# Residual sums as transposes that open the accumulation, and routed experts in pairs of half tiles of 256 rows

## The edit

It does two things. In the third stage, the residual summands `x2` and `x1`, which were added by an fp32 product with the identity at the end of the accumulation, come first as a transpose that opens it. In the fourth stage a slot's 512 rows are two half tiles of 256 rows, each with an expert of its own: 136 half tiles in 34 rounds. Up products, Gelu and the bias sum come in halves; DVE stages two experts into a slot, now ahead of the weighting product; PE waits for the bias sum of the round before in place of the weighting product; the rows of a slot come in two DMAs; the tables that place the tiles have 136 columns in place of 72.

```diff
-TILES = (TOP * TOKENS + EXPERTS * (TILE - 1)) // TILE
-TILES += TILES % 2
+HALF = TILE // 2
+HALVES = (TOP * TOKENS + EXPERTS * (HALF - 1)) // HALF
+HALVES += -HALVES % (2 * SLOTS)
+ROUNDS = HALVES // (2 * SLOTS)
...
+                    for h in range(2):
+                        at_row = sp.value_load(tile_at[0:1, bass.ds(j * (2 * SLOTS) + (2 * s + h), 1)], min_val=0, max_val=EXPERTS * REGION)
+                        if h == 0:
+                            sp.wait_ge(rises("m_ids", s), read)
+                        sp.dma_start(routed[:, s, h * (SUB // 2):(h + 1) * (SUB // 2), :], routed_dram[bass.ds(at_row, HALF), :].rearrange(
+                            "(a p) d -> p a d", p=P)).then_inc(sem("m_rows_in", s), 16)
...
-                then(V.tensor_tensor(ge, tile_no.unsqueeze(2).to_broadcast([P, TILES, EXPERTS]),
-                                     upto.unsqueeze(1).to_broadcast([P, TILES, EXPERTS]), ALU.is_ge))
+                then(V.tensor_tensor(ge, tile_no.unsqueeze(2).to_broadcast([P, HALVES, EXPERTS]),
+                                     upto.unsqueeze(1).to_broadcast([P, HALVES, EXPERTS]), ALU.is_ge))
...
+            def stage(s, chosen_two):
+
+                for h, e in enumerate(chosen_two):
+                    V.tensor_copy(tile(s, 5 + 3 * h), up_w[:, bass.ds(e + 1, 1), :].rearrange("p a f -> p (a f)"))
+                    V.tensor_copy(tile(s, 7 + 3 * h)[:, 0:FC], up_b[:, bass.ds(e + 1, 1), :].rearrange("p a f -> p (a f)"))
+                    V.tensor_copy(tile(s, 7 + 3 * h)[:, P:2 * P], down_b[:, bass.ds(e, 1), :].rearrange("p a d -> p (a d)"))
+                    V.tensor_copy(expert_now[:, s, 2 * h:2 * h + 2], expert_no[:, 0, bass.ds(e, 1)].to_broadcast([P, 2]))
+                    last = V.tensor_copy(tile(s, 6 + 3 * h), down_w[:, bass.ds(e + 1, 1), :, :].rearrange("p a c d -> p (a c d)"))
+                last.then_inc(sem("m_staged", s), 1)
...
                     dve.wait_ge(*at("m_down_psum", s, n))
-                    V.tensor_tensor(squares(tile(s, 3)), squares(bank(s, 1)),
-                                    tile(s, 7)[:, P:2 * P].unsqueeze(1).to_broadcast([P, SUB, P]), ALU.add).then_inc(sem("m_biased", s), 1)
+                    for h in range(2):
+                        last = V.tensor_tensor(squares(tile(s, 3))[:, 2 * h:2 * h + 2, :], squares(bank(s, 1))[:, 2 * h:2 * h + 2, :],
+                                               tile(s, 7 + 3 * h)[:, P:2 * P].unsqueeze(1).to_broadcast([P, 2, P]), ALU.add)
+                    last.then_inc(sem("m_biased", s), 1)
                     dve.wait_ge(sem("m_biased", s), n)
+                    if more:
+                        stage(s, next_two)
                     V.tensor_tensor(squares(tile(s, 11)), squares(tile(s, 3)),
                                     row_weight[:, s, 3, :].unsqueeze(2).to_broadcast([P, SUB, P]), ALU.mult).then_inc(sem("m_y", s), 1)
-                    if more:
-                        stage(s, n * SLOTS + s)
...
-                        A.activation(tile(s, 12 + c), bank(s, (1 + c) % 4), ACT.Gelu, bias=tile(s, 7)[:, c:c + 1]).then_inc(rises(f"m_h{c}", s), 1)
+                        for h in range(2):
+                            cols = slice(h * HALF, (h + 1) * HALF)
+                            last = A.activation(tile(s, 12 + c)[:, cols], bank(s, (1 + c) % 4)[:, cols], ACT.Gelu, bias=tile(s, 7 + 3 * h)[:, c:c + 1])
+                        last.then_inc(rises(f"m_h{c}", s), 1)
...
                     for b in range(WIDE):
+                        T.matmul(squares(psum[:, 4, :])[:, b, :], squares(mid_columns)[:, b, :], ident[:], is_transpose=True,
+                                 start=(b == 0), stop=False, skip_group_check=True)
                         for k in range(2):
-                            T.matmul(squares(psum[:, 4, :])[:, b, :], squares(widened[:, k * BANK:(k + 1) * BANK])[:, b, :], w2_gnn[:, k, :],
-                                     start=(b == 0 and k == 0), stop=False, skip_group_check=True)
-                        last = T.matmul(squares(psum[:, 4, :])[:, b, :], squares(mid_columns)[:, b, :], ident[:], start=False, stop=True,
-                                        skip_group_check=True)
+                            last = T.matmul(squares(psum[:, 4, :])[:, b, :], squares(widened[:, k * BANK:(k + 1) * BANK])[:, b, :], w2_gnn[:, k, :],
+                                            start=False, stop=(k == 1), skip_group_check=True)
                     last.then_inc(marks("c_ff_psum"), 1)
...
                     for b in range(WIDE):
-                        T.matmul(squares(psum[:, 7, :])[:, b, :], squares(attended)[:, b, :], W["L1_gnn_Wo"][:], start=(b == 0), stop=False,
-                                 skip_group_check=True)
-                        last = T.matmul(squares(psum[:, 7, :])[:, b, :], squares(block_in)[:, b, :], ident[:], start=False, stop=True,
+                        T.matmul(squares(psum[:, 7, :])[:, b, :], squares(block_in)[:, b, :], ident[:], is_transpose=True,
+                                 start=(b == 0), stop=False, skip_group_check=True)
+                        last = T.matmul(squares(psum[:, 7, :])[:, b, :], squares(attended)[:, b, :], W["L1_gnn_Wo"][:], start=False, stop=True,
                                         skip_group_check=True)
...
-                    pe.wait_ge(sem("m_y", s), n)
+                    if again:
+                        pe.wait_ge(sem("m_biased", s), n - 1)
                     for c in range(FC):
-                        T.matmul(bank(s, (1 + c) % 4), tile(s, 5)[:, c * P:(c + 1) * P], tile(s, 2), start=True, stop=True).then_inc(rises(f"m_up{c}_psum", s), 1)
+                        for h in range(2):
+                            cols = slice(h * HALF, (h + 1) * HALF)
+                            last = T.matmul(bank(s, (1 + c) % 4)[:, cols], tile(s, 5 + 3 * h)[:, c * P:(c + 1) * P], tile(s, 2)[:, cols],
+                                            start=(h == 0), stop=True, skip_group_check=True)
+                        last.then_inc(rises(f"m_up{c}_psum", s), 1)
```

More of the change, by code:

```diff
@@ L38 @@
 REGION = TOKENS + TILE
-PART = TOKENS + SLOTS * TILE
+PART = TOKENS + 2 * SLOTS * TILE
 CHUNKS = 8
@@ L188, in table @@
         def table(k, cols):
-            return states[:, 8 * k:8 * (k + 1), :].rearrange("p n b -> p (n b)")[:, 0:cols]
+            return states[:, 16 * k:16 * (k + 1), :].rearrange("p n b -> p (n b)")[:, 0:cols]
         def squares(ap):
@@ L288, in build @@
         row_weight = sb("row_weight", [P, SLOTS, 4, SUB])
-        expert_now = sb("expert_now", [P, SLOTS])
+        expert_now = sb("expert_now", [P, SLOTS, SUB])
         row_token = sb("row_token", [P, SLOTS, SUB], U32)
         row_to = sb("row_to", [P, SLOTS, SUB], U32)
-        pad_shift = sb("pad_shift", [P, SUB])
-        tile_at = sb("tile_at", [P, TILES], I32)
-        tile_expert = sb("tile_expert", [P, TILES], I32)
+        pad_shift = sb("pad_shift", [P, SLOTS, SUB])
+        tile_at = sb("tile_at", [P, HALVES], I32)
+        tile_expert = sb("tile_expert", [P, HALVES], I32)
         next_row_i = sb("next_row_i", [P, EXPERTS], I32)
@@ L424, in _ @@
                 sp.wait_ge(sem("out_stored", s), 16 * AJ + 1)
-            with sp.Fori(0, TILES // SLOTS) as j:
+            with sp.Fori(0, ROUNDS) as j:
                 (read,) = early(sp, at("m_ids", 0, j)[1])
                 for s in range(SLOTS):
[L428 to L431, removed]
+                    for h in range(2):
[4 more added lines that the diff above has]
+                            "(a p) d -> p a d", p=P)).then_inc(sem("m_rows_in", s), 16)
             for c in range(CHUNKS):
@@ L435, in _ @@
             for s in range(SLOTS):
-                sp.wait_ge(sem("m_added", s), 16 * SUB * (TILES // SLOTS))
+                sp.wait_ge(sem("m_added", s), 16 * SUB * (ROUNDS))
             def load_parts(c):
@@ L595, in _ @@
             pool.wait_ge(*done("c_hs_psum", LANES - 1, AJ))
-            nc.gpsimd.iota(table(0, EXPERTS * (TOKENS // TILE)), pattern=[[0, EXPERTS], [TILE, TOKENS // TILE]],
+            nc.gpsimd.iota(table(0, EXPERTS * (TOKENS // HALF)), pattern=[[0, EXPERTS], [HALF, TOKENS // HALF]],
                            base=0, channel_multiplier=0, allow_small_or_imprecise_dtypes=True)
-            nc.gpsimd.iota(table(1, TILES), pattern=[[1, TILES]], base=0, channel_multiplier=0,
+            nc.gpsimd.iota(table(1, HALVES), pattern=[[1, HALVES]], base=0, channel_multiplier=0,
                            allow_small_or_imprecise_dtypes=True).then_inc(sem("table_consts"), 1)
@@ L613, in _ @@
             place_rows(1, again=False)
-            with pool.Fori(0, TILES // SLOTS - 1) as j:
+            with pool.Fori(0, ROUNDS - 1) as j:
                 place_rows(j + 2)
@@ L990, in tile_tables @@
                 dve.wait_ge(sem("d_counted"), J * SLOTS + 1)
-                steps, tile_no, cells = table(0, EXPERTS * (TOKENS // TILE)), table(1, TILES), table(2, 8 * B)
```

(62 more changed lines are left out.)

## What the kernel has to compute

```python
# third layer (per batch of 128 tokens), its end
x2 = layernorm(x1 + (attention(x1) @ Wo + bo), g2, be2)
m  = gelu(x2 @ W1 + b1) @ W2 + b2
y  = layernorm(x2 + m, g3, be3)

# fourth layer: one shared expert, and two of eight for every token
shared = gelu(x @ W1s + b1s) @ W2s + b2s
topw, topi = top_k(softmax(x @ Wr), 2); topw = topw / sum(topw)
h    = gelu(x @ W1p[e] + b1p[e])          # 128 -> 512, per expert e
priv = h @ W2p[e] + b2p[e]                # 512 -> 128
out  = x + shared + sum over e of mask[e] * priv[e]
```

## Baseline

| | |
|---|---|
| median of three runs | 2236.0 us |
| the profiled execution, its own time | 2237.7 us |
| its span in the trace | 2235.9 us |
| busy over the span: PE, DVE, ACT, POOL | 85%, 61%, 58%, 46% |
| waits of PE from 1640 to 2120 us | none listed |
| waits of PE from 690 to 1560 us, longest sums | 14.8 us "issue" (5 times), 8.7 us for `sums_inv` (25 times), 7.4 us for the ACT copy of L1239 (29 times) |
| one slot's row transposes, round at 1804 us | 4 instructions, 0.60 us |
| DVE bias sum of the second slot (L1070), same round | starts at 1804.46 us |
| PE in the 40 slices of the page | `5999876666669999999999999999499999999960` |

### Profiler output for the unedited kernel

How to read it: one execution, slowest core, us unless ns; L and a number is a source line. 1 busy time by engine, 2 the same in 40 slices (tenths; PEclk the granted TensorE clock), 3 DMA queues, 4 the chain that set the end, 5 groups by cost and what they waited for, 6 DMA issues and landing times. The chain is left out here.

```text
span 2235.9 us, 46066 instructions
## 1 busy us (share of the span) xinstructions
PE 1910.2 (85%) x14120; PEld 1441.6 (64%) x14152; DVE 1368.7 (61%) x5815; ACT 1305.9 (58%) x3185; POOL 1036.0 (46%) x1554
## 2 busy tenths in 40 slices
PE   5999876666669999999999999999499999999960
PEld 4777644444347777777777777777367777777750
DVE  4666545555548887878787878887434444444436
ACT  3888744444447767777776767777244444444420
POOL 4565411111114665555555656565445555555540
PEclk9999999999879999999999999999799999999985
DMA  2222150000000111111111111111322222222269
GB/s 63 66 75 66 50 128 0 0 0 0 0 1 25 40 41 40 40 32 40 31 39 41 40 41 36 37 35 33 77 69 69 73 76 69 68 73 76 70 249 396
DMA packets 124143, 134.45 MB, mean 60 GB/s; under 512 B 19392, under 2 KB 101696, under 8 KB 119872
## 3 DMA queue, kind: packets, MB, share of 16 engines
q1 hardware_dynamic: 103152, 94.65, 13.9%
q0 software_dynamic: 17408, 36.21, 4.9%
q10 hardware_dynamic: 3408, 1.48, 0.3%
HBM read 68.51 MB, written 63.77 MB: 59 GB/s over the span
## 5 line engine op out<-in xcount | busy, mean ns | idle before, releaser
L609 POOL DMA_INDIRECT routed_out<-room,row_token x288 | 286.4, 994 | 77.1 <-issue 64.1
L556 POOL DMA_INDIRECT routed_rows<-routed,row_idx x256 | 254.5, 994 | 64.5 <-issue 61.4
L1603 PEld LDWEIGHTS psum<-room 128*128 128x128 f32 x2304 | 265.7, 192 | 17.2 <-issue 17.2
L1603 PE MATMUL psum<-room 128*128 128x128 f32 x2304 | 268.8, 275 | 0.0
L1597 PE MATMUL psum<-room 128*128 128x512 f32 x576 | 254.0, 594 | 0.0
L1273 PE MATMUL psum<-ident,room 128*128 128x128 f32 x1408 | 198.7, 280 | 48.6 <-ACT room L1105 20.4
L1264 ACT ACTIVATE room<-psum,room 128x512 f32<-128x512 f32 x288 | 198.0, 688 | 53.7 <-PE psum L1597 53.7
L1372 PEld LDWEIGHTS psum<-room,gate_v 128*128 128x128 f32 x768 | 102.6, 202 | 188.9 <-DVE room L763 187.0
L1070 DVE TENSOR_TENSOR room<-psum,room 128x512 f32<-128x512 f32 x72 | 49.8, 692 | 285.1 <-PE psum L1603 285.1
L498 POOL TENSOR_TENSOR starts<-ones 128x1 f32<-128x1 f32 x104 | 21.3, 205 | 419.8 <-DVE routed L856 243.1
L1372 PE MATMUL psum<-room,gate_v 128*128 128x128 f32 x768 | 125.8, 303 | 103.5 <-DVE room L763 103.5
(11 more groups left out here) (245 smaller groups left out, 4513.2 us busy)
## 6 DMA issues: line engine op xcount, KB each, us to landing
routed<-routed_rows SPq DMA_DIRECT2D x72, 264.0 KB, 3.0
room<-routed_out SPq DMA_DIRECT2D x16, 1024.0 KB, 17.9
room<-in_x SPq DMA_DIRECT2D x32, 256.0 KB, 3.0
x_scratch<-room SPq DMA_DIRECT2D x32, 256.0 KB, 3.0
room<-x_scratch SPq DMA_DIRECT2D x32, 256.0 KB, 2.9
y_scratch<-room SPq DMA_DIRECT2D x32, 256.0 KB, 2.3
states<-y_scratch SPq DMA_DIRECT2D x8, 1024.0 KB, 13.1
out<-states SPq DMA_DIRECT2D x8, 1024.0 KB, 16.1
```

The source lines that it names most:

```text
L556: pool.indirect_dma_start(routed_dram, bass.IndirectOffsetOnAxis(ap=row_idx[:, s % SLOTS, b, k:k + 1], axis=0), routed[:, s % SLOTS, b, :] ...
L609: pool.indirect_dma_start(parts_dram, bass.IndirectOffsetOnAxis(ap=row_token[:, s, a:a + 1], axis=0), squares(tile(s, 11))[:, a, :], None) ...
L1603: last = T.matmul(squares(bank(s, 1))[:, a, :], squares(tile(s, 12 + c))[:, a, :], tile(s, 6)[:, c * P:(c + 1) * P], start=(a == 0 and c = ...
```

## Forecast, written ahead of the run

The prediction took TensorE to bound the third and fourth stages where the change acts. 2236 - 25 (fourth stage) - 22 (third stage) + 3 (tables) = 2192 us, range 2178 to 2209.

## Measured

New time over old: 0.983, so faster.

The changed kernel takes 2197.9 us (median of four runs, 2195.11 to 2199.22) against 2235.6 us: a ratio of 0.983, interval 0.9813 to 0.9847, or 38 us.

What follows compares the result with a forecast made beforehand.

Steps and rivals of the forecast that it cites:

- two rounds less save 25 us: Fourth stage, bound by TensorE: 36 rounds of 14.89 us (536 us) become 34 of 15.04 (511 us), 25 us less.
- a round would grow by 0.15 us: Fourth stage: 16 up instructions (7.03 us) become 32 of 256 columns at 0.224 us (7.18 us); a round goes from 14.89 to 15.04.
- VectorE's staging of a second expert: Fourth stage: two stagings end near 1807.5, the second slot's up products start at about 1808.2; copies stay hidden by 0.7 us.
- the strongest way to a slower kernel: Fourth stage: VectorE releases the second slot 2 us late in 34 rounds, costing 68 us, about 2260 us; chance of slower 0.06.
- the longer tables between the stages: Gap between third and fourth stages, where TensorE is idle: the longer tile tables cost 3 us.
- the third stage's term: Third stage, 32 groups: transposes remove 256 TensorE instructions at 0.117 us, 30 us; 22 us counted as saved.
- the few waits: Third stage: TensorE's few waits take back some of the 30 us removed, leaving 22 us counted.
- the sum, 2192 us: Whole kernel: 2236 less 25 (fourth stage) less 22 (third stage) plus 3 (tables) gives 2192 us.

## Afterwards

### Why the prediction was right, and where its sum was not

The kernel became 38 us faster, 2235.6 to 2197.9 us, for two reasons. The routed experts need 34 rounds in place of 36 at nearly the same 14.9 us a round: with whole tiles put back and only the residual sums changed, the kernel took 2223.9 us, so half tiles bring 26: two rounds of 14.9 us, less what half tiles cost elsewhere. And the attention sum of the third stage lost four instructions in each of 32 groups at a place where TensorE was what ran on: with that sum alone put back the kernel took 2212.0 us, so it brings 14. The feed-forward sum of the same stage lost as many instructions and brings nothing (2199.0 us with it alone put back).

- The prediction said that the fourth stage is bound by TensorE, and that two rounds less save 25 us. Right: TensorE is busy for all of a stretch of 460 us there after too, and from its first up products to its last down products the stage became 27.6 us shorter. The changed kernel with 36 rounds took 2229.9 us, 32.0 more, and its two extra rounds are 29.8 us of that.
- It said that a round would grow by 0.15 us, from 14.89 to 15.04, since up products of 256 columns would cost 0.224 us each. A round grew to 14.92. The 32 up products take 6.91 us from their start to the start of the down products, 0.216 us each. Half of the slip: it divided the busy time of a row by its instructions, and that time reaches past the start of the next row (7.03 us busy, 6.87 from start to start, for 16 up products before). By distances from start to start the same straight line gives 0.218 us, and 0.09 us more a round. The rest is the line itself: the up products grew by 0.04 us.
- It said that VectorE's staging of a second expert would end 0.7 us before TensorE needs it, and named a miss there as the strongest way to a slower kernel (2260 us). After a round's first up products start, the copies for its second slot end 2.8 us later and the up products that need them start about 3.5 us later: the margin was as forecast, and no wait of TensorE appeared.
- It put 3 us on the longer tables between the stages; that gap grew by 4.5 us. VectorE's table work, from the first count to the cast of the tiles' experts, grew from 7.8 to 10.8 us, the 3 us of the forecast. Most of the other 1.5 us goes with the rows, which now come in four DMAs: the second slot's transposes start 2.7 us after the first slot's, before 1.3. That was not tested by itself.
- The step that failed is the third stage's term. Of 30 us of TensorE work that the transposes remove, the prediction lost 8 to "the few waits" and counted 22. The stage gave 12.7 us when its sums were changed alone. The waits listed before were small, but they do not say what the stage can lose; what counts is where TensorE would wait once it came earlier. From the first maximum over the attention scores to the reciprocal of the softmax sums, VectorE's queue takes 9.2 to 9.7 us in each of 28 groups, with one listed pause (0.45 us in the group that was read): in the kernel before, in the changed one, and with the feed-forward sum's old form. The feed-forward sum lies inside that stretch, and TensorE must wait at its end. With that sum's old form put back, 128 instructions more, the kernel took 2199.0 us against 2197.9, the same within the intervals.
- The new wait that the profile names first after the change is for a copy on ScalarE, 15.7 us. It was not the cause: with that copy moved ahead the kernel took 2196.4 us, and the wait for the reciprocal grew from 9.2 to 32.5 us. With the reciprocal also moved ahead by two steps in VectorE's queue, it took 2182.8 us, 13.6 less, so VectorE's order did hold the stage. These 13.6 us have the size of what the feed-forward sum lost, but it is not shown that they are the same: what went is VectorE's own wait for TensorE ahead of the scaling of the attention output, 14.8 us in 28 groups, which the kernel before had as well (14.1 us). TensorE now waits 13.9 us for that scaling.
- That the sum, 2192 us, came within 6 us of 2197.9 is in part luck, since errors of opposite sign took 4 us off a miss of nearly 10. By the trace everything up to the third stage's last products gave 13.9 us in place of 22, the gap cost 4.5 in place of 3, the fourth stage gave 27.6 in place of 25, and the end was 1.4 us shorter, which was not forecast and which no run explains.

The Trainium skill, in "Perfetto Trace Analysis", section "Transposes", says that a logical transpose should be issued as a transpose and not as a matmul. The trace agrees on the price: a square of the attention sum takes 0.45 us as four instructions before and 0.34 as three after. On the kernel's time it holds for one of the two sums only. The same page, under "Optimization Strategy", says to find the gaps on the contended engine and what releases them; here the release that the trace named first, the ScalarE copy, was not the one that held the stage, as the move of that copy alone showed.

### What to carry to other kernels

Before pricing work taken from the busiest engine, find the next place where that engine must meet another, and follow the other's queue back to where the two last met: if that queue is full, what is saved between the two meetings is lost, even if the trace lists hardly any wait there. A new wait after a change names the first thing that is late, not the one that sets the pace; move it and see whether the time or only the wait moves. A run that gains as much as was lost has not shown that it gained the same thing: look which wait went. Where a stage ran in rounds that one engine filled, counting the rounds saved was a good forecast here (25 us against 27.6), and the other engines' extra work ended before it was needed.

### What the runs showed of the hardware

Halving the columns of an fp32 matmul instruction cost almost nothing: 16 up products of 512 columns took 6.87 us from start to the next block (1804.70 to 1811.57 before), 32 of 256 took 6.91 us, both at a granted clock of 1.00. At 128 columns 32 instructions took 3.57 us (1788.62 to 1792.19). Per column that is 0.84, 0.84 and 0.87 ns; PE's load of weights stayed hidden, although its busy share in the fourth stage rose to 435 of 460 us. The next block before:

```profile
1811.57 3.73 PE L1603 MATMUL psum<-room 128*128 128x128 f32 x32
```

An fp32 transpose that opens an accumulation goes to the product that adds to it without a gap (PE after, the attention sum):

```profile
765.21 0.29 PE L1563 MATMUL psum<-ident,room 128*128 128x128 f32 x1
765.33 0.39 PE L1565 MATMUL psum<-w_L_gnn_Wo,room 128*128 128x128 f32 x2
765.55 0.27 PE L1563 MATMUL psum<-ident,room 128*128 128x128 f32 x1
```

ScalarE paid more for halves than TensorE: a Gelu of 512 columns took 688 ns, one of 256 took 470 ns, 68% for half the columns. One behind the other they overlap a little: 16 of 256 columns took 6.88 us, 0.43 us each, against 6.91 us of TensorE's up products that feed them. It stayed off the path.
